# State-space scan: the bf16 broadcast products over all 128 rows of TensorE instead of 32

### What is the reference?

```python
A = -jnp.exp(A_log)
dbc = jnp.einsum('ble,ce->blc', x, W_dbc)
delta, Bm, Cm = jnp.split(dbc, [DT_RANK, DT_RANK + N_STATE], axis=-1)
delta = jax.nn.softplus(jnp.einsum('blr,er->ble', delta, W_dt) + b_dt)
dA = jnp.exp(delta[..., None] * A)
dBx = (delta * x)[..., None] * Bm[:, :, None, :]
# h_t = dA_t * h_(t-1) + dBx_t along the sequence
y = jnp.einsum('blen,bln->ble', hs, Cm)
return y + Dp * x
# between layers: mean of each two neighbouring positions
```

### Which lines change?

The selector gets one 128-row matrix for each quarter q, with ones only in the rows of q, and the limbs of A one 128-row matrix for each channel, with zeros outside its quarter's rows. Each bf16 product reads all 128 rows of `row`. As `al` is a third larger with one layer than it was with three, it holds one layer at a time: the limbs of layers 1 and 2 are sent when the last delta product of the layer before is done, in 72 transfers of one destination row each. `cz` has a layout with the same two windows of 32 columns and less padding.

```diff
-        al = sb("al", [128, 3, 16, 128], BF16)
-        cz = [sb(f"cz{k}", [128, PAIRS // 2, 2, 48]) for k in range(3)]
+        al = sb("al", [128, HALF, 128], BF16)
+        cz = [sb(f"cz{k}", [128, PAIRS // 2, 4, 16]) for k in range(3)]
...
-        sel = sb("sel", [128, 128], BF16)
+        sel = sb("sel", [128, 4, 128], BF16)
...
             def limbs_of_A(l):
+                if l:
+                    sp.wait_ge(S["s_db"], FIRST[l] * STEPS)
                 for c in LIMB9:
                     for b in range(2):
-                        sp.dma_start(al[16 * b + c:128:32, l, :, 64 * b:64 * b + 64], as3[:, l, c % 3, :]).then_inc(S["s_al"], 16)
+                        for q in range(4):
+                            r = 32 * q + 16 * b + c
+                            sp.dma_start(al[r:r + 1, 16 * q:16 * q + 16, 64 * b:64 * b + 64], as3[16 * q:16 * q + 16, l, c % 3, :]).then_inc(S["s_al"], 16)
...
-                if p0 == 0:
-                    limbs_of_A(1)
-                    limbs_of_A(2)
+                if p0 + 2 in FIRST[1:]:
+                    limbs_of_A(layer_of(p0 + 2))
...
-                            nc.scalar.activation(cz[k][h, :, :, 8 * b:8 * b + T], psS[h, cone].rearrange("p (t m h) -> p m h t", t=T, h=2),
+                            nc.scalar.activation(cz[k][h, :, 0:4:3, 8 * b:8 * b + T], psS[h, cone].rearrange("p (t m h) -> p m h t", t=T, h=2),
...
-                    r = slice(32 * q, 32 * q + 32)
-                    last = nc.tensor.matmul(psX[:, s % 2, 16 * v:16 * v + 16, :], sel[r, :], row[k][r, :, 1, t * PAIRS:(t + 1) * PAIRS],
+                    last = nc.tensor.matmul(psX[:, s % 2, 16 * v:16 * v + 16, :], sel[:, q, :], row[k][:, :, 1, t * PAIRS:(t + 1) * PAIRS],
                                             start=True, stop=True)
...
-                        pe.wait_ge(S["s_al"], 18 * 16 * (3 if l else 1))
+                        pe.wait_ge(S["s_al"], 72 * 16 * (l + 1))
...
-                r = slice(32 * q, 32 * q + 32)
                 for v in range(ne):
-                    last = nc.tensor.matmul(psD[i % 2][:, v * COLS:(v + 1) * COLS], al[r, l, j + v, :], row[k][r, j + v, 0, :], start=True, stop=True)
+                    last = nc.tensor.matmul(psD[i % 2][:, v * COLS:(v + 1) * COLS], al[:, 16 * q + j + v, :], row[k][:, j + v, 0, :], start=True, stop=True)
```

More of the change, by code:

```diff
@@ L1100, in by_quarter @@
         return lay(np.broadcast_to(a.reshape(4, 1, 16, -1), (4, 2, 16, a.size // HALF)).reshape(128, -1))
-    sel = np.zeros((4, 2, 16, 2, HALF), ml_dtypes.bfloat16)
+    sel = np.zeros((4, 2, 16, 4, 2, HALF), ml_dtypes.bfloat16)
     for b in range(2):
-        sel[:, b, (0, 3, 6), b] = 1
+        for q in range(4):
+            sel[q, b, (0, 3, 6), q, b] = 1
     wdbc = inp["L0_tok_W_dbc"]
@@ L1120 @@
         "bdt": by_quarter(lay(inp["L0_tok_b_dt"].T)),
-        "sel": sel.reshape(128, 128),
+        "sel": sel.reshape(128, 4, 128),
         "ident": np.eye(128, dtype=f),
```

### Where does the old version spend its time?

How to read it: one execution, slowest core, us unless ns; L and a number is a source line. 1 busy time by engine, 2 the same in 40 slices (tenths; PEclk the granted TensorE clock), 3 DMA queues, 4 the chain that set the end, 5 groups by cost and what they waited for, 6 DMA issues and landing times. The chain is left out here.

```text
span 8269.1 us, 154433 instructions
## 1 busy us (share of the span) xinstructions
PE 7016.7 (85%) x43998; PEld 2912.8 (35%) x43998; DVE 7342.6 (89%) x7888; ACT 4738.7 (57%) x10919; POOL 6187.3 (75%) x2676
## 2 busy tenths in 40 slices
PE   6888888888888888888888888888888888859979
PEld 2333333333333333333333333333333333236645
DVE  6999999999999999999999999999999999943358
ACT  5666666666666666666666666666666666523322
POOL 6888888888888888888888888888888888800000
PEclk9655555555555555555555555555555555565569
DMA  1101100100111011001111111111111111120000
GB/s 28 25 23 25 25 24 24 25 25 23 25 25 25 23 25 25 24 24 25 32 35 35 36 36 34 35 35 36 36 35 36 35 36 36 26 35 0 0 0 15
DMA packets 579385, 221.95 MB, mean 27 GB/s; under 512 B 361722, under 2 KB 579037, under 8 KB 579294
## 3 DMA queue, kind: packets, MB, share of 16 engines
q1 hardware_dynamic: 579294, 220.82, 10.7%
HBM read 56.87 MB, written 33.95 MB: 11 GB/s over the span
## 5 line engine op out<-in xcount | busy, mean ns | idle before, releaser
L266 POOL TENSOR_TENSOR h<-h 128x1024 f32<-128x1024 f32 x2624 | 6126.6, 2348 | 1031.8 <-DVE h L303 890.3
L402 ACT ACTIVATE h<-psD 128x480 f32<-128x480 f32 (+1 forms) x6312 | 3529.8, 589 | 2189.9 <-PE psD L482 2166.6
L303 DVE TENSOR_TENSOR h<-h,psX 128x1024 f32<-128x1024 f32 x2630 | 3211.2, 1221 | 298.6 <-POOL h L266 211.8
L482 PE MATMUL psD<-row,al 32*128 32x160 bf16 x16832 | 2835.1, 317 | 462.2 <-ACT h L402 429.3
L298 DVE TENSOR_TENSOR psX<-psX,bt 128x1024 f32<-128x1024 f32 x2630 | 3220.7, 1225 | 4.1 <-PE psX L425 4.1
L494 PE MATMUL psC<-h,cz 128*32 128x320 f32 x16832 | 2629.6, 717 | 5.2 <-DVE h L303 3.0
L482 PEld LDWEIGHTS psD<-row,al 32*128 32x128 bf16 x16832 | 1382.2, 116 | 2041.9 <-ACT h L402 1636.4
L425 PE MATMUL psX<-row,sel 32*128 32x512 bf16 x5260 | 1528.2, 577 | 543.9 <-DVE h L303 508.0
L425 PEld LDWEIGHTS psX<-row,sel 32*128 32x128 bf16 x5260 | 268.5, 98 | 2092.6 <-DVE h L303 1349.6
L494 PEld LDWEIGHTS psC<-h,cz 128*32 128x32 f32 x16832 | 414.7, 137 | 512.7 <-issue 359.5
L699 POOL TENSOR_TENSOR hT<-hx,hT 128x352 f32 (+1 forms) x17 | 15.7, 924 | 670.0 <-ACT hx L918 670.0
(11 more groups left out here) (122 smaller groups left out, 4009.4 us busy)
## 6 DMA issues: line engine op xcount, KB each, us to landing
row<-d SPq DMA_DIRECT2D x789, 80.0 KB
row<-d SPq DMA_DIRECT2D x1578, 40.0 KB
y<-ysb SPq DMA_DIRECT2D x2630, 8.0 KB, 1.7
yld<-y SPq DMA_DIRECT2D x112, 160.0 KB, 2.4
xin<-xT_in SPq DMA_DIRECT2D x150, 80.0 KB, 1.8
xprev<-xT_in SPq DMA_DIRECT2D x75, 160.0 KB, 2.6
x<-xin SPq DMA_DIRECT2D x113, 80.0 KB, 2.2
xprev<-x SPq DMA_DIRECT2D x37, 160.0 KB, 2.5
```

What stands on the lines that cost most here:

```text
L266: nc.gpsimd.tensor_tensor(now, now, before, ALU.mult).then_inc(S["s_u"], 1)
L303: nc.vector.tensor_tensor(now, now, psX[:, s % 2].rearrange("p e n -> p n e"), ALU.add).then_inc(S["s_h"], 1)
L402: nc.scalar.activation(hb[ke][:, :, :, e0:e0 + ne].rearrange("p t n e -> p (t n) e"), psD[i % 2][:, 0:ne * COLS].rearrange("p (e c) -> p c ...
L482: last = nc.tensor.matmul(psD[i % 2][:, v * COLS:(v + 1) * COLS], al[r, l, j + v, :], row[k][r, j + v, 0, :], start=True, stop=True)
```

### How long did it take before?

| | |
|---|---|
| time, median of 3 runs | 8268.74 us (8267.33 to 8271.5) |
| profiled execution, its own time / span | 8271.07 us / 8269.1 us |
| VectorE busy | 7342.6 us (89%) |
| TensorE busy | 7016.7 us (85%) |
| GpSimd busy | 6187.3 us (75%) |
| ScalarE busy | 4738.7 us (57%) |
| granted TensorE clock, mean | 0.57 |

### What happened to the run time?

New time over old: 1.0212, so slower.

The changed kernel takes 8448.24 us (8425.52 to 8454.57, 4 runs) against 8268.17 us before: 180 us more, a ratio of 1.0212 with a 95% interval of 1.0193 to 1.0231. The profiled execution took 8425.52 us, the fastest of the four, with a span of 8423.3 us against 8269.1 us, so the traces have 154 us to account for.

The account below looks back on a forecast made before the run. VectorE was taken to set the scan's pace. From 8269 us, +31 (limbs at start), +84 (limbs at two boundaries), +40 (TensorE behind at low clock) and -80 (chunk boundaries) gave 8344; predicted 8340 us, range 8240 to 8620.

Parts of the forecast that it names:

- VectorE sets the pace, and TensorE can give back only part of its idle time: In the scan: VectorE idles 36.2 of 566 us before the add; TensorE returns part only if its clock rises.
- the way to the other side that was named: First layer: full clock removes nearly all 36.2 of 566 us, 270 us, less 115 for limbs: 8115 us; faster 0.17.
- the far side: The forecast's strongest faster case, 8115 us, from 270 us saved in a first layer of 4,200 us; faster 0.17.
- The 30 us a chunk: Scan chunks: if the clock stays low, TensorE becomes the bound at about 30 us; time beyond 8600 us; slower 0.75.
- the 4 us added: Scan chunks: selector products run serially, some 0.4 us more for each of 10 slots at 1.2 GHz, 4 us a chunk.
- The clock rises with all rows active: In the scan: TensorE's clock, granted 0.54 before, rises at least part of the time, so the scan about keeps pace.
- The limbs at the start: +31 us: Before the first load of x: 72 limb transfers a layer instead of 18 add 31 us.
- The limbs at the two boundaries: +42 us each, nothing hides them: Before layers 1 and 2: limbs wait for the last deltas, the next deltas wait for them; 42 us each, +84.
- Higher clock at the boundaries: -0.3 us a chunk, -80 us in all: Chunk boundaries: gain of about 0.3 us a chunk, limited by waits for VectorE and ScalarE; 263 chunks give -80 us.
- TensorE falling behind at the low clock: +40 us: In the scan: TensorE falls behind in stretches at the low clock, costing about +40 us.
- the two clock terms: In the scan: the chunk-boundary gain of -80 us and TensorE falling behind at the low clock, about +40 us.

### Why was the prediction right in its direction and wrong in its size?

The main cause of the 180 us is the sending of the limbs of A, in 72 transfers a layer at moments that nothing covers. With that sending alone put into the kernel before, and all products on 32 rows, it took 8401.93 instead of 8272.07 us: 130 us. The other 50 us are the net of a loss in the first layer and small gains behind it. Before the change the first layer took 4016.3 us for 150 chunks, 26.8 us each. With full-row products, and a clock that drops twice a chunk, its chunks were 27.31 us long in about 100 of the 150.

- **VectorE sets the pace, and TensorE can give back only part of its idle time.** Right. VectorE's two operations take 1224 and 1221 ns as before. Even with a first-layer clock of 0.98, which added products brought about, the kernel took 8255.93 us; the way to the other side that was named, 8115 us, did not come near. One reading behind it was wrong: the chunk was put at 28.1 us, where 212 adds of 10 a chunk in 566 us make it 26.7. So the first layer was put at 4,200 us instead of 4,016. That changes the far side by 12 us and the forecast not at all. The 30 us a chunk that were to follow from a low clock don't come out of the rows either: TensorE's 87% of such a chunk and the 4 us added make 27.
- **The clock rises with all rows active.** Right: 0.57 to 0.88 over the span. The Trainium skill ("TensorE: Matmul & The Clock Gate", "What's actually happening") says that a gate lets through part of the pulses according to how busy TensorE has been recently. The traces here agree that the clock moves while the program runs, between 0.53 and 0.99 within one chunk. Busy time alone does not order the kernels, though: from 3000 to 3200 us TensorE was busy 173.68 us at 0.54 before the change and 148.66 us at 0.88 after it.
- **The limbs at the start: +31 us.** The start moved from 65.57 to 101.96 us, 36.4 us. The term was a little small because the new transfers are also slower to issue, 45.79 us for 72 (0.64 us each) against 10.46 us for 18 (0.58 us each).
- **The limbs at the two boundaries: +42 us each, nothing hides them.** Right in mechanism: VectorE stood 45.4 us at the boundary into the second layer and 45.5 at the next. Leaving the two sendings out took 85 us off.
- **Higher clock at the boundaries: -0.3 us a chunk, -80 us in all.** This is the step that failed. It took the wait at each chunk's end as shorter in every chunk. Where the clock stayed up it was: 26.55 us a chunk instead of 26.8. Behind the first layer the gain was 11 us in the second layer and 6 us in all the rest. But in most of the first layer the clock fell just ahead of the chunk's end, where a selector pair took 1.04 us instead of 0.60 and a group of y products 1.29 instead of 0.74. The last exponentials came late, and VectorE waited 1.98 us for GpSimd instead of 1.22. The layer lost 45 us besides its stall.
- **TensorE falling behind at the low clock: +40 us.** A loss of this size came, for another reason. VectorE hardly ever waited for a selector product outside the two stalls (98.2 us in all, 91 of them the stalls). The loss came by the exponentials and GpSimd. Taken together, the two clock terms were put at -40 us and came out near +50; the limbs were put at 115 us and came out at 130. Of the 108 us by which the forecast of 8340 us fell short, about 90 lie in the clock terms, whose sum had the wrong sign, and 15 in the limbs.

That the clock is the cause of this second part, and not the longer queue of full-row products, was tried directly. With the limbs sent once the kernel took 8363.66 us. With 19 more full-row products in each chunk, on which TensorE is busy 70.5 of 566 us, or 3.3 us a chunk, it took 8255.93 us, and the first-layer chunk went to 26.55 us. Eight of them near the end of the chunk did the same (8256.36 us). The added products change TensorE's queue as well as its clock, but the changed kernel without them has chunks of 26.55 us too, where its clock is 0.96.

Serial selector products alone did not explain it. With them on 32 rows again, side by side, and the limbs sent once, the kernel took 58 us more than with both kinds of product on 128 rows, at a clock of 0.716 instead of 0.874. Its first layer took 4094.9 us against 4090.2, and the 58 us lay almost wholly in the layers behind. The Trainium skill ("TensorE: Matmul & The Clock Gate", "The mechanism") says that products on different 32-row strips overlap in the array. The kernel before agrees, with 0.61 us for two products whose mean is 572 ns, and the changed one shows the pair at 1.04 us when the clock is low. That 32-row products made the low clock nearly harmless, and that full-row ones need a clock close to full to break even, fits all these times; it is a reading of them and was not tested by itself.

Open is what fixes the chunk at 27.31 us. Two kernels with limbs sent once, the one with serial and the other with side-by-side selector pairs, have it at first-layer clocks of 0.87 and 0.70. Open too is why the profiled execution of the changed kernel ran about the first third of the first layer at 26.55 us a chunk and only the rest at 27.31. With limbs sent once the profiled execution changed over after the eighth chunk, so the moment varies. The other three executions of the changed kernel, 22 to 29 us longer at clocks of 0.872 to 0.874, probably changed over earlier; only one of the four has a trace.

### What carries over to other kernels?

Count transfers, not bytes, when a layout of constants changes, and ask what is running while they are issued: 72 transfers of 2 KB held the whole core for 45 us, twice. A mean clock says little about a stage that waits on one place in each period: the first layer took the same time within 5 us at clocks of 0.87 and 0.70. Look at the clock and at the durations just ahead of that place. Where TensorE is off the bound but its last products of a period are on it, a few products of no use ahead of them can be worth more than they cost; here 8 in each chunk were.

### What did the runs show that had not been expected?

- Extra work made the kernel with limbs sent once some 105 us faster (8363.66 to 8255.93 us), past the kernel before, although the 36 us of the start were still in it.
- The same program has chunks of 26.55 us and of 27.31 us in one execution, each kind for many chunks on end, at granted clocks of 0.96 and 0.88.
- With the selector products side by side again, at a clock of 0.70, the first layer's chunk was again 27.3 us, as with serial ones at 0.87.
- Clock and time are not ordered alike over these kernels: 0.57 with 32-row products takes 8268 us, 0.716 with full-row delta products alone 8422 us, 0.733 to 0.750 with full-row selector products alone 8575 to 8694 us, 0.874 with both 8364 us (the last three with 36 us at the start).
